# Local attention in 32-row column tiles, keys loaded per item, and output projections with split normalisation

**Profile.** The page is one execution under the profiler, slowest core; times in us unless marked ns, Lnnn a source line. Parts: engine busy times, 40 slices in busy tenths (PEclk is TensorE's granted clock), DMA queues, the critical chain, the costliest instruction groups (busy, mean ns, idle before and its releaser), DMA issues. The chain is left out here.

```text
span 4738.2 us, 101656 instructions
## 1 busy us (share of the span) xinstructions
PE 4094.9 (86%) x36732; PEld 2178.2 (46%) x36740; DVE 3546.6 (75%) x5746; ACT 2758.3 (58%) x4340; POOL 2233.6 (47%) x1997
## 2 busy tenths in 40 slices
PE   7799999786986963299999999999988999999787
PEld 3344444443544831144454444444544545555454
DVE  7899999565754458988988989888126878888685
ACT  2477777323324325487787877877114766667463
POOL 4222222332751567888888888879000222222322
PEclk9899999898996976599999999999998999999998
DMA  4311111014303534454555555545213221222001
GB/s 125 79 38 37 37 37 39 9 29 97 69 10 112 156 91 115 93 141 139 159 140 137 161 141 151 138 140 168 71 66 117 59 64 56 56 64 60 27 1 36
DMA packets 262720, 410.97 MB, mean 87 GB/s; under 512 B 52225, under 2 KB 139343, under 8 KB 262071
## 3 DMA queue, kind: packets, MB, share of 16 engines
q1 hardware_dynamic: 255217, 385.75, 29.9%
q0 software_dynamic: 6912, 18.88, 1.6%
q10 hardware_dynamic: 234, 1.46, 0.1%
HBM read 351.84 MB, written 53.37 MB: 86 GB/s over the span
## 5 line engine op out<-in xcount | busy, mean ns | idle before, releaser
L973 DVE CUSTOM_DVE_ANT_0 banks<-banks,l3s_table 128x1024 f32<-128x1024 f32 x512 | 620.3, 1240 | 128.0 <-PE banks L893 123.1
L1054 ACT ACTIVATE l3s_probs<-banks 128x512 f32<-128x512 f32 x1024 | 542.4, 595 | 258.0 <-PE banks L893 139.1
L2610 POOL TENSOR_TENSOR l_dbx<-l_u,l_bc 128x1024 f32<-128x1024 f32 x256 | 614.7, 2401 | 134.2 <-DVE banks L2990 103.8
L968 DVE TENSOR_REDUCE l0s_peak<-banks 128x1 f32<-128x1024 f32 x512 | 604.9, 1213 | 58.5 <-PE banks L893 58.2
L1054 ACT ACTIVATE l0s_probs<-banks 128x512 f32<-128x512 f32 x1024 | 535.8, 602 | 173.6 <-PE banks L893 171.7
L2620 POOL TENSOR_TENSOR l_ys<-l_ys,l_hc 128x1024 f32<-128x1024 f32 x240 | 579.6, 2415 | 105.7 <-DVE l_hc L3001 101.3
L2822 ACT ACTIVATE banks<-l_dt,l_decay 128x512 f32<-128x512 f32 x512 | 346.3, 688 | 241.8 <-DVE banks L2990 237.9
L2738 PE MATMUL banks<-l_ha,l_ring 128*128 128x512 f32 x1024 | 446.1, 593 | 0.0
L2738 PE MATMUL banks<-l_hb,l_ring 128*128 128x512 f32 x1024 | 443.4, 594 | 1.7 <-DMA l_ring<-in_l2f_stream 1.6
L893 PE MATMUL banks<-l3s_q_st,l3s_k_st 122*32 122x512 bf16 x4096 | 356.0, 386 | 33.3 <-issue 23.3
L2990 DVE TENSOR_TENSOR_SCAN banks<-banks,l_carry,l_dbx 128x512 f32<-128x512 f32 x256 | 329.5, 1289 | 71.9 <-ACT banks L2822 44.1
(11 more groups left out here) (480 smaller groups left out, 7552.1 us busy)
## 6 DMA issues: line engine op xcount, KB each, us to landing
l_bc<-l_bc_rows SPq DMA_DIRECT2D x256, 512.0 KB, 5.5
l_ring<-in_l2f_stream SPq DMA_DIRECT2D x176, 512.0 KB, 6.6
l3s_table<-bias_tables SPq DMA_DIRECT2D x16, 960.0 KB
y_rows<-l1f_out_b SPq DMA_DIRECT2D x80, 128.0 KB, 1.9
qk_parts<-l0q_q_parts SPq DMA_DIRECT2D x48, 128.0 KB, 2.4
qk_parts<-l0q_k_parts SPq DMA_DIRECT2D x48, 128.0 KB, 2.4
l0s_q_st<-qk_parts SPq DMA_DIRECT2D x64, 96.0 KB
l0s_k_st<-qk_parts SPq DMA_DIRECT2D x64, 96.0 KB
```

Source lines behind the costliest of these rows:

```text
L968: nc.vector.tensor_reduce(out=peak[:, b % 2, t:t + 1], in_=s1[t % 2], axis=AX, op=ALU.max, negate=True).then_inc(s1_used, 1)
L973: nc.vector.tensor_tensor_reduce(out=s1[t % 2], in0=s1[t % 2], in1=rows, scale=1.0, scalar=LOW, op0=ALU.add, op1=ALU.max, accum_out=peak[: ...
L1054: nc.scalar.activation(columns(probs[b % 2][:, t, :], half * 512, (half + 1) * 512), scores, ACT.Exp, scale=scale).then_inc(s2_used, 1)
L2610: nc.gpsimd.tensor_tensor(dbx[:, at:at + 2], u[:, 2 * mh:2 * mh + 2], bc[:, load % BR, 0].unsqueeze(1).to_broadcast([P, 2, TB]), ALU.mult)\
```

**Timings so far.**

| what | value |
|---|---|
| time, median of 3 runs | 4741.96 us (4738.15 to 4747.0) |
| the profiled execution's own time / its span | 4740.01 / 4738.2 us |
| busy share of the span: PE, DVE, ACT, POOL | 86%, 75%, 58%, 47% |
| mean granted TensorE clock (share of full) | 0.929 |
| local core, 1122 to 1347 us, transfers of turned maxima: one issue, median | 0.616 us |
| the same, time to landing, min / median / max | 2.8 / 3.4 / 12.3 us |
| 1200 to 1300 us, busy: PE, DVE, ACT, POOL | 96.46, 79.25, 39.24, 75.06 us |
| one maximum (`l1s_negmax`), 128x768 | 958 ns |
| `l1s_rsum` (reciprocal) on GpSimd, 128x8 | 1641 ns |

**Task.**

```python
def _L1_attn_ref(x, Wq, bq, Wk, bk, Wv, bv, Wo, bo):       # 16 heads of 16, 2 key/value heads, window 64
    q = (x @ Wq + bq).reshape(b, s, 16, 16).transpose(0, 2, 1, 3)
    k, v = ...                                             # the same with 2 heads
    kp = jnp.pad(k, ((0, 0), (0, 0), (32, 32), (0, 0)))    # vp alike
    idx = jnp.arange(s)[:, None] + jnp.arange(64)[None, :]
    k_win, v_win = kp[:, :, idx], vp[:, :, idx]
    scores = jnp.einsum('bgrsd,bgswd->bgrsw', q.reshape(b, 2, 8, s, 16), k_win)
    probs = jax.nn.softmax(scores, axis=-1)
    out = jnp.einsum('bgrsw,bgswd->bgrsd', probs, v_win)
    return out.transpose(...).reshape(b, s, 256) @ Wo + bo
# the other three projections: y @ w_o.T of the first attention (l0o), x @ (W + lilora).T + b (l0f),
# ctx @ Wo.T of the last attention (l3o)
```

**Patch.** The core: scores are made in four column tiles of 32 queries, each over its own 96 keys instead of 192, with four buffers instead of two; the second pass is cut into four tiles of 32 keys; the product with V comes one slot later and without a drain of TensorE; the reciprocal moves from GpSimd to VectorE; keys are asked for item by item from SyncE's queue. The projections: normalisation is applied by ScalarE, statistics and shift stay on VectorE, row buffers double, the products get three output buffers, `y` is transposed without a copy, the bias is added as three bf16 parts, and the loops are unrolled. `SplitNorm` makes its shift by four one-input operations.

```diff
 # projection
-        b = s.sb("b", [1, 2, D])
-        pre, post = PreNorm(chip, s, source, turned, head), PostNorm(chip, s, 2, banks=(2, 4))
+        xt = s.sb("xt", [P, 2, KC, TB])
+        post = [SplitNorm(chip, s, f"post{i}") for i in range(2)]
+        post_rows = [s.sb(f"post_rows{i}", [P, BT, D]) for i in range(2)]
+        outs = [chip.psum[:, i:i + 2, :].rearrange("p b (k d) -> p (b k) d", d=D) for i in (2, 4, 6)]
...
+                wait(pe, xt_ready, n + 1)
+                wait(pe, post_ready, n - OUTS + 1)
                 for k in range(BT):
-                    if k == BT // 2 and not last_block:
-                        pre.tensor(pe, n + 1)
+                    if k == BT // 2 and n + 1 < NB:
+                        turn(n + 1)
                     if bias is not None and k % 2 == 0:
-                        nc.tensor.matmul(post.outs[parity][:, k:k + 2, :], chip.ones[0:1, :], b[:], start=True, stop=False)
+                        nc.tensor.matmul(out[:, k:k + 2, :], ones[:], b_rows[:].unsqueeze(1).to_broadcast([P, 2, D]),
+                                         start=True, stop=False)
...
         @block.vector
+            for n in range(NB):
+                wait(v, post_ready, n - 1)
+                v.wait_ge(projected, n + 1)
+                post[n % 2].statistics(v, lambda k: outs[n % OUTS][:, k, :])
+                if own_norm and n + 3 < NB:
+                    pre_shift(n + 3)
+                if own_norm and n + 4 < NB:
+                    pre_statistics(n + 4)
...
+                post[n % 2].vector(v, n // 2)
...
         @block.gpsimd
+            for n in range(NB):
+                post[n % 2].gpsimd(g, n // 2)
...
+                if n:
+                    add(n - 1)
...
         @block.scalar
+            for n in range(NB):
+                if n + 1 < NB:
+                    copy(n + 1)
+                if own_norm and n + 2 < NB:
+                    pre_apply(n + 2)
+                if n:
+                    post_apply(n - 1)
+                if ahead and n == BT:
+                    ahead.sum(act)
+            post_apply(NB - 1)
 # SplitNorm.vector
-        self.nc.vector.scalar_tensor_tensor(out=self.shift[:], in0=self.mean_var[:, :, 0], scalar=-1.0, in1=self.rstd[:],
-                                            op0=ALU.mult, op1=ALU.mult).then_inc(self.shift_ready, 1)
+        for k in range(BT):
+            last = self.nc.vector.tensor_scalar(self.shift[:, k:k + 1], self.mean_var[:, k, 0:1], self.rstd[:, k:k + 1],
+                                                -1.0, ALU.mult, ALU.mult)
+        last.then_inc(self.shift_ready, 1)
 # windowed_core
-    KEYS = P + window
+    BLOCK = 32
+    KEYS = BLOCK + window
-        s1 = [chip.psum[:, 2 * i:2 * i + 2, :].rearrange("p b (k t) -> p (b k) t", k=2) for i in range(2)]
+        s1 = [chip.psum[:, i, 0:2 * CT * KEYS].rearrange("p (k t) -> p k t", t=KEYS) for i in range(4)]
...
+                if n % PARTS == 0 and n + PARTS < CHUNKS:
+                    stacks.load_keys(sp, n // PARTS + 1)
...
-                wait(pe, max_ready, group - 1)
+                wait(pe, max_ready, group - 3)
+                queries, scores = q_st[chunk % SLOTS], s1[group % 4]
+                for r in range(0, P, BLOCK):
+                    nc.tensor.matmul(scores[r:r + BLOCK], chip.identb[:, r:r + BLOCK],
+                                     mask[:, r:r + KEYS].unsqueeze(1).to_broadcast([P, 2 * CT, KEYS]),
+                                     start=True, stop=False)
                 for half in range(2):
-                    pair = s1[group % 2][:, 2 * half:2 * half + 2, 0:KEYS]
-                    nc.tensor.matmul(pair, chip.identb[:], mask[:].unsqueeze(1).to_broadcast([P, 2, KEYS]),
-                                     start=True, stop=False)
                     for k in range(CT):
                         at = (t0 + k) * P
-                        last = nc.tensor.matmul(pair[:, k, :], queries[0:STACK, 2 * j + half, k * P:(k + 1) * P],
-                                                k_st[0:STACK, g, b, at:at + KEYS], start=False, stop=(k == CT - 1))
+                        for r in range(0, P, BLOCK):
+                            last = nc.tensor.matmul(scores[r:r + BLOCK, 2 * half + k, :],
+                                                    queries[0:STACK, 2 * j + half, k * P + r:k * P + r + BLOCK],
+                                                    k_st[0:STACK, g, b, at + r:at + r + KEYS],
+                                                    start=False, stop=(half == 1 and k == CT - 1))
...
-                pe.drain()
-                pe.sem_inc(pv_done, 1)
+                last.then_inc(pv_done, 1)
...
-                    if j == 0 and 0 <= 2 * n - 1 < PAIRS:
+                    if j == 1 and 0 <= 2 * n - 1 < PAIRS:
                         values(2 * n - 1)
-                    if j == 2 and 0 <= n < CHUNKS:
+                    if j == 3 and 0 <= n < CHUNKS:
                         values(2 * n)
...
             def turn(pair):
...
+                v.wait_ge(out_turned, pair + 1)
+                nc.vector.reciprocal(rsum[pair % 2][:], turned[pair % 2][:, :, HD:HD + 1]).then_inc(inverted, 1)
...
-                nc.gpsimd.tensor_tensor(rsum[pair % 2][:], turned[pair % 2][:, :, HD:HD + 1], minus[:], ALU.pow)\
-                    .then_inc(inverted, 1)
...
         @block.scalar
-            stacks.load_keys(act, 0, 1, BATCH, stacks.k_ready[0])
-            stacks.load_keys(act, 1, 0, BATCH, stacks.k_ready[1])
```

More of the change, by code:

```diff
@@ L383, in projection @@
     nc = chip.nc
+    PARTS = 3
+    OUTS = 3
     with ExitStack() as ctx:
@@ L386, in projection @@
         w = s.sb("w", [P, KC, D])
-        b = s.sb("b", [1, 2, D])
-        pre, post = PreNorm(chip, s, source, turned, head), PostNorm(chip, s, 2, banks=(2, 4))
+        xt = s.sb("xt", [P, 2, KC, TB])
+        post = [SplitNorm(chip, s, f"post{i}") for i in range(2)]
+        post_rows = [s.sb(f"post_rows{i}", [P, BT, D]) for i in range(2)]
+        outs = [chip.psum[:, i:i + 2, :].rearrange("p b (k d) -> p (b k) d", d=D) for i in (2, 4, 6)]
         loaded, weight_ready = s.sem("loaded"), s.sem("weight_ready")
-        projected = s.sem("projected")
+        turned_in, xt_ready, projected = s.sem("turned"), s.sem("xt_ready"), s.sem("projected")
+        post_ready, added = s.sem("post_rows_ready"), s.sem("added")
+        own_norm = source is None
+        if own_norm:
+            pre = [SplitNorm(chip, s, f"pre{i}") for i in range(2)]
+            pre_rows = [s.sb(f"pre_rows{i}", [P, BT, D]) for i in range(2)]
+            rows_ready = s.sem("rows_ready")
+        if bias is not None:
+            b_raw, b_rest = s.sb("b_raw", [PARTS, D]), s.sb("b_rest", [PARTS, D])
+            b_cut, b_rows = s.sb("b_cut", [PARTS, PARTS, D], BF16), s.sb("b_rows", [P, D], BF16)
+            ones = s.sb("ones", [P, P], BF16)
+            cleared, bias_ready = s.sem("cleared"), s.sem("bias_ready")
         if lora:
@@ L400, in projection, with block_rows @@
         block = ctx.enter_context(nc.Block())
+        def block_rows(n):
+            if not turned:
+                return chip.x[:, n * BT:(n + 1) * BT, :]
+            at = (n - n % 2) * 2
+            return chip.x[:].rearrange("p (t h) d -> p t h d", h=2)[:, at:at + BT, n % 2, :]
         @block.sync
@@ L405, in _ @@
             if bias is not None:
-                sp.dma_start(b[:], repeated(bias, 2)).then_inc(loaded, 16)
+                sp.dma_start(b_raw[:], bass.AP(tensor=bias.tensor, offset=bias.offset, ap=[[0, PARTS], [1, D]]))\
+                    .then_inc(loaded, 16)
             if lora:
@@ L414, in _, with turn @@
         def _(pe):
-            pre.tensor(pe, 0)
+            def turn(n):
+                if not own_norm:
+                    rows = source[:, n * BT:(n + 1) * BT, :]
+                elif n == 0:
+                    rows = head.rows
+                else:
+                    rows = pre_rows[n % 2]
+                    wait(pe, rows_ready, n)
+                wait(pe, xt_ready, n)
+                for k in range(BT):
+                    for c in range(KC):
+                        columns = chip.psum[:, c, k * P:(k + 1) * P]
+                        if turned:
+                            columns = chip.psum[:, c, :].rearrange("p (q g r) -> p g q r", q=4, r=32)[:, k]
+                        last = nc.tensor.transpose(columns, rows[:, k, c * P:(c + 1) * P], chip.ident[:])
+                last.then_inc(turned_in, 1)
+            turn(0)
             pe.wait_ge(loaded, 16 * loads)
@@ L444, in step, with pre_statistics, pre_shift, cut_bias @@
                 last.then_inc(projected, 1)
-            paired(pe, NB, lambda n, par: step(n, par, isinstance(n, int) and n == NB - 1))
         @block.vector
         def _(v):
-            pre.vector(v, 0)
+            def pre_statistics(n):
+                wait(v, rows_ready, n - 2)
```

(103 more changed lines are left out.)

38 lines of the change are left out of this document (19 added, 19 removed).

**After the run.** Change in run time: -1.6%.

The kernel after takes 4665.14 us (4663.26 to 4669.09), the one before 4743.53 us beside it: a ratio of 0.9837, with a 95% interval of 0.982 to 0.9854, 78 us less. From the page of the kernel after: span, busy time by engine, granted clock in 40 slices (tenths of full speed).

What follows compares the result with a forecast made beforehand. TensorE bounds the core's steady part, then the maxima's path; in the projections no engine is full. Savings of 35 (steady core), 12 (start) and 36 (projections) make 83 us, taking 4742 to about 4660 us, range 4620 to 4700.

Steps and rivals of the forecast that it cites:

- Projections: Four projections: normalisation moved to ScalarE, doubled buffers and bf16 bias save 8 to 11 us each, 36 in all.
- the pace left: Projections: each of eight blocks falls from 7.4 or 6.5 us to about 6.
- Short column tiles: Local core scores: four 32-wide tiles run side by side, so a scoring group falls from 0.66 to about 0.43 us.
- The strongest way to the other side: Core scores: tiles cost 54 ns per instruction, a group 1.08 us, 128 groups lose 54; about 4770 us (slower: 0.04).
- Steady core: Local core's steady part: a chunk falls from 6.1 to 5.0 us, 32 times 1.1 saves 35 us.
- the path of the maxima's rows: Local core: four row transfers issue in 2.75 us, land some 3 us later, and bind before TensorE's 4.4 us a chunk.
- Start of the core: Local core's start: TensorE waits 15.44 us behind bulk key transfers; keys item by item return 12 us.

**Why the total was right and its parts were not.**

The change took 78 us off 4743.5 us (forecast: about 4660 us, measured 4665). The main cause is the four projections: 55.7 of the 80.7 us that the changed stages lost, the local core 25.0. The forecast had 36 and 47. Two errors of opposite sign met, and the scan took back 7.7 us: that the total came within 5 us is luck.

- Projections, forecast 36 us, measured 55.7. The forecast read rightly that no engine was full, but did not say what set the pace; the runs point to VectorE's chain of statistics, wait for GpSimd's root, and rows. Its step that failed was the pace left: about 6 us a block, where l0o came to 4.3, TensorE's own products and transposes. Its sum does not come out either: eight blocks that fall from 7.4 or 6.5 us to 6 give 11 or 4 us a projection, not 8 to 11. With the rows written by VectorE again a block of l0o took 5.5 us and the four stages 36.0 us more. With the bias product in f32 again l1o took 17.7 us more and l0f 12.5, since it lies on TensorE's path by then. The shift had no term: made by one two-input operation, as the mixture's norm made it before, it cost the projections 24.7 us, because that operation lasted 2.31 us beside GpSimd's 2.35 us add, where four one-input ones take 0.58. These parts do not add up, as each stands on the same chain.
- Short column tiles, forecast 0.43 us a scoring group, measured 0.34 (twenty products, sixteen of them of 96 columns): 768 column times in place of 1536 took 0.34 us in place of 0.66, so four tiles run side by side. The strongest way to the other side, a price of 54 ns per product, did not happen. With scores of 128 queries over 192 keys in two buffers again, the core was 25.7 us longer.
- Steady core, forecast 35 us (5.0 us a chunk), measured 7.4 (5.9 a chunk), though TensorE's own work at full pace is 4.0. The forecast named the right bound, the path of the maxima's rows (from a chunk's first pass over GpSimd, VectorE and small transfers to its second pass): TensorE waited 46.4 us for them. The step that failed is that it had no term for the keys amid the chunks. With the keys in bulk at the start again the steady part took 151.8 us, 4.7 a chunk, near the 5.0 of the forecast; so loading them item by item cost 35.7 us there. Some 22 us of this are longer row waits; the rest is about what TensorE's busy time grew by at the lower clock behind the longer stops (147.3 against 131.8 us; granted clock 0.88 against 0.99 with bulk keys, and 0.98 in the core before). More lead hides it as well: with the first pass three chunks ahead instead of two the row waits fell to 3.7 us and the steady part by 28.2.
- Start of the core, forecast 12 us, measured 17.1. But the same edit was a loss on balance: with the keys in bulk again the start was 18.4 us longer, the whole core 18.2 us shorter. Keys amid the chunks delay the rows. That it is not the queue alone is shown (with the keys on ScalarE's queue the steady part stayed at 185.6 us; with the queries there it fell to 176.4); whether the shared transfer engines or ScalarE's issues then held it was not separated.
- Not foreseen: the scan, whose code is untouched, lost 7.7 us. It took 1743.5 and 1745.2 us in the two kernels with the old projections and 1748.6 to 1754.6 in the twelve with the new ones, whichever single part was undone. The untouched L3 attention swung between 898.4 and 915.7. The cause stays open.

A better version came of it: the first pass three chunks ahead, with keys two chunks earlier, takes 4632.3 us, 0.9765 of the kernel before. Bulk keys together with more lead were not tried.

**What to carry to other kernels.**

Once an engine is made faster, size the next bound with every transfer that runs beside it, and not by its queue alone: moving the keys to another queue gave back 1.9 us, taking them out of the loop 35.7. Follow the loop over as many stages as the lead allows; here one more chunk of lead was worth 28 us, somewhat more than the narrow score products with their four buffers (24). Beside long GpSimd operations, even a tiny two-input operation of VectorE in SBUF may last as long as they do: use a form with one tensor input. Judge a part of a large program by its stage in the trace, since an untouched stage moved by up to 17 us between these kernels.

**What the runs showed of the hardware.**

- A 128x4 operation of VectorE with two tensor inputs took 2307 ns at the median beside GpSimd's 128x1024 add, and 161 ns at its shortest; four 128x1 operations with one tensor input took about 204 ns each beside the same add. The Trainium skill, "SBUF — State Buffer", section "SBUF: two separate sides", says that VectorE with two SBUF inputs and a GpSimd operation that reads SBUF take one pair of ports in turn, each for a whole instruction; the rows agree.
- A bias product of one f32 row by 512 columns (two instructions in the trace) took 1.05 us from start to start, a bf16 one of 128 rows 0.22; the eight f32 instructions between two of them took 1.93 us beside the first and 1.72 beside the second.
- Sixteen products of 96 columns, in four column tiles, with a weight load each, took 0.17 us (1187.02 to 1187.19): about 11 ns each.
- After a stop of 3.44 us the granted clock was 0.50 for 4.6 us, its lower level (1.2 of 2.4 GHz): the next product with V (eight instructions) took 1.07 us, and 0.60 when the clock was full again.
